# Features of a linear attention: folded weights against projection and 16-row matmuls on row tiles

## The edit

The folded weights are gone. Twice 128 rows of query and key weights are loaded so that a head's 16 query rows and 16 key rows lie on different tiles of 32 rows; two heads share a tile, and the projection is loaded into the same rows with zeros in the rows of the other head. Once per chunk `project` makes queries and keys of all heads with two full matmuls, ScalarE copies both banks (`copy_queries`), and for each head two matmuls of 32 rows make the features, the query on row tile 0 or 2 and the key on row tile 1 or 3. The chunk's projection takes a turn of its own in the rotation of the two bank pairs. Sixteen loads take the place of two in the prologue. The mask `blockmask` is only declared in another place.

```diff
-        pfold = sb("pfold", [P, 2 * H1, P])
+        wqk = sb("wqk", [P, 2, P])
+        pj = sb("pj", [P, 2, 2, P])
+        qk = sb("qk", [P, 2, 2, CW])
...
+        def head_tile(h, k):
+            return h // HG, 32 * (2 * (h % HG // 2) + k), h % 2
+
+        feature_order = [('project', 0)]
+        for n in range(H1 * CH):
+            if n % H1 == H1 - 1 and n // H1 + 1 < CH:
+                feature_order.append(('project', n // H1 + 1))
+            feature_order.append(('head', n))
+        feature_at = {e: m for m, e in enumerate(feature_order)}
+
+        def feature_banks(e):
+            at = 2 + 2 * (feature_at[e] % 2)
+            return slice(at, at + 2)
...
-            load(wqkv16[:, :, :], w_qkv_heads, fold_loaded)
-            load(proj_s[:, :, :], proj, fold_loaded)
+            sp.wait_ge(consts, 1)
+            for h in (0, 1, 2, 3):
+                for k in range(2):
+                    _, at, odd = head_tile(h, k)
+                    rows = slice(at + HD * odd, at + HD * odd + HD)
+                    load(wqkr[rows, :, :], w_qkv_heads[:, H1 * k + h:H1 * k + h + HG + 1:HG, :], fold_loaded)
+                    load(pj[rows, :, odd, :], proj[:, h:h + HG + 1:HG, :], fold_loaded)
...
+            link(pool.memset(pj[:, :, :, :], 0.0))
...
-                act.wait_ge(fold_mm, t + 1)
-                act.activation(pfold[:, 4 * t:4 * t + 4, :], ps[:, 5, :].rearrange("p (h f) -> p h f", h=4),
-                               ACT.Copy).then_inc(fold_ready, 1)
...
+            def copy_queries(t):
+                e = ('project', t)
+                act.wait_ge(f_mm, feature_at[e] + 1)
+                act.activation(qk[:, t % 2, :, :], ps[:, feature_banks(e), :], ACT.Copy).then_inc(qk_copied, 1)
...
-                for n in range(4 * t, 4 * t + 4):
-                    ins = mm(ps[:, 5, P * (n % 4):P * (n % 4) + P], wqkv16[:, n, :], proj_s[:, n % H1, :])
-                ins.then_inc(fold_mm, 1)
...
+            def feature_banks_free(e):
+                m = feature_at[e]
+                if m >= 2:
+                    what, n = feature_order[m - 2]
+                    pe.wait_ge(qk_copied if what == 'project' else f_ready, n + 1)
+
+            def project(t):
+                e = ('project', t)
+                pe.wait_ge(hT2_ready[0], t + 1)
+                feature_banks_free(e)
+                for g in range(2):
+                    ins = mm(ps[:, feature_banks(e).start + g, :], wqk[:, g, :],
+                             hT[:, 0, 1 + CW * t:1 + CW * t + CW])
+                ins.then_inc(f_mm, 1)
+
             def features(n):
+
                 t, h = n // H1, n % H1
+                e = ('head', n)
                 if h == 0:
-                    pe.wait_ge(hT2_ready[0], t + 1)
-                if n >= 2:
-                    pe.wait_ge(f_ready, n - 1)
+                    pe.wait_ge(qk_copied, t + 1)
+                feature_banks_free(e)
                 for k in range(2):
-                    ins = mm(ps[:, 2 + 2 * (n % 2) + k, :], pfold[:, H1 * k + h, :],
-                             hT[:, 0, 1 + CW * t:1 + CW * t + CW])
+                    g, at, odd = head_tile(h, k)
+                    ins = mm(ps[:, feature_banks(e).start + k, :], pj[at:at + 32, g, odd, :],
+                             qk[at:at + 32, t % 2, g, :])
                 ins.then_inc(f_mm, 1)
...
+            project(0)
             features(0)
             features(1)
             for t in range(CH + 2):
@@ -1580,6 +1628,8 @@
                     if n < H1 * CH:
                         block_scores(n)
                     if n + 2 < H1 * CH:
+                        if ('project', t + 1) in feature_at and h + 2 == H1 - 1:
+                            project(t + 1)
                         features(n + 2)
                     if 1 <= n <= H1 * CH:
                         block_values(n - 1)
```

More of the change, by code:

```diff
@@ L94, in adaln_two_layers @@
         causal = sb("causal", [P, P], BF16)
-        blockmask = sb("blockmask", [P, P])
         upto = sb("upto", [P, P], BF16)
@@ L124, in adaln_two_layers @@
         wvT = sb("wvT", [P, D])
-        pfold = sb("pfold", [P, 2 * H1, P])
+        blockmask = sb("blockmask", [P, P])
+        wqk = sb("wqk", [P, 2, P])
+        pj = sb("pj", [P, 2, 2, P])
+        qk = sb("qk", [P, 2, 2, CW])
         woutT = sb("woutT", [P, D])
@@ L154, in adaln_two_layers @@
         early = pT[:, :, :, :].rearrange("p a h s -> p (a h s)")
-        wqkv16 = early[0:HD, 0:3 * H1 * D].rearrange("p (h d) -> p h d", h=3 * H1)
-        proj_s = early[0:HD, 3 * H1 * D:4 * H1 * D].rearrange("p (h d) -> p h d", h=H1)
-        woutr = early[:, 4 * H1 * D:4 * H1 * D + D]
+        wqkr = early[:, 0:2 * D].rearrange("p (g d) -> p g d", g=2)
+        woutr = early[:, 2 * D:3 * D]
         eq9 = sb("eq9", [P, CT, NP])
@@ L255, in adaln_two_layers @@
         v2_ready = sem("v2_ready")
+        qk_copied = sem("qk_copied")
         f_mm = sem("f_mm")
@@ L734, in _, with exp_feature @@
                    .then_inc(ffn_copied, 1)
-            def exp_min(n):
-                act.wait_ge(f_mm, n + 1)
+            def copy_queries(t):
+                e = ('project', t)
+                act.wait_ge(f_mm, feature_at[e] + 1)
+                act.activation(qk[:, t % 2, :, :], ps[:, feature_banks(e), :], ACT.Copy).then_inc(qk_copied, 1)
+            def exp_feature(n):
+                e = ('head', n)
+                act.wait_ge(f_mm, feature_at[e] + 1)
                 if n >= 2:
@@ L742, in exp_min @@
                 eq_ = expq[:, n % 2, :, :]
-                link(act.activation(eq_, ps[:, 2 + 2 * (n % 2):4 + 2 * (n % 2), :], ACT.Relu, scale=-1.0))
+                link(act.activation(eq_, ps[:, feature_banks(e), :], ACT.Relu, scale=-1.0))
                 act.activation(eq_, eq_, ACT.Exp, scale=-1.0).then_inc(f_exp, 1)
@@ L761, in between @@
                     act.activation(gates[:, at, :], lg[:, at, :], ACT.Exp).then_inc(r_exped, 1)
-            exp_min(0)
-            exp_min(1)
+            copy_queries(0)
+            exp_feature(0)
+            exp_feature(1)
             for t in range(CH + 2):
                 for h in range(H1):
-                    if H1 * t + h + 2 < H1 * CH:
-                        exp_min(H1 * t + h + 2)
+                    n = H1 * t + h
+                    if n + 2 < H1 * CH:
+                        if ('project', t + 1) in feature_at and h + 2 == H1 - 1:
+                            copy_queries(t + 1)
+                        exp_feature(n + 2)
                     between(t, h)
@@ L885, in _ @@
             link(dve.scalar_tensor_tensor(gate[:, :, :], gsgn[:, :, :], -1.0, gabs[:, :, :], ALU.add, ALU.mult))
-            dve.wait_ge(fold_loaded, 16 * 7)
+            dve.wait_ge(fold_loaded, 16 * 21)
             dve.wait_ge(w_loaded, 16 * 4)
-            dve.wait_ge(fold_mm, 2 * H1 // 4 + 1)
+            dve.wait_ge(fold_mm, 1)
             dve.tensor_tensor(wog[:, :], wq[:, 3, :], gate[:, 0, :], ALU.mult).then_inc(fold_ready, 1)
             dve.tensor_copy(wvT[:, :], ps[:, 5, 0:P]).then_inc(fold_ready, 1)
+            dve.tensor_copy(wqk[:, :, :], ps[:, 5, 2 * P:4 * P].rearrange("p (g d) -> p g d", g=2))\
+               .then_inc(fold_ready, 1)
             dve.tensor_tensor(woutT[:, :], ps[:, 5, P:2 * P], gate[:, 2, :], ALU.mult).then_inc(fold_ready, 1)
@@ L1057, in feature @@
                     dve.wait_ge(s_mm, n - 1)
-                dve.scalar_tensor_tensor(feat[:, n % 2, :, :], ps[:, 2 + 2 * (n % 2):4 + 2 * (n % 2), :],
+                dve.scalar_tensor_tensor(feat[:, n % 2, :, :], ps[:, feature_banks(('head', n)), :],
                                          1.0, expq[:, n % 2, :, :], ALU.add, ALU.max).then_inc(f_ready, 1)
@@ L1285, in _ @@
             ins.then_inc(mod_mm, 1)
-            pe.wait_ge(fold_ready, CH)
+            pe.wait_ge(fold_loaded, 16 * 21)
+            for g in range(2):
+                pe.transpose(ps[:, 5, P * (2 + g):P * (3 + g)], wqkr[:, g, :], identf[:, :])
             pe.transpose(ps[:, 5, 0:P], wvrow[:, :], identf[:, :])
             pe.transpose(ps[:, 5, P:2 * P], woutr, identf[:, :]).then_inc(fold_mm, 1)
-            pe.wait_ge(fold_ready, 10)
+            pe.wait_ge(fold_ready, 7)
+            pe.wait_ge(v_ready, CH)
             def score_piece(a):
```

## The computation

```python
qkv = x @ w_qkv.T                      # x: 2048 x 128, after norm and modulation
q, k, v = jnp.split(qkv, 3, axis=-1)
...
qp = jax.nn.elu(jnp.einsum('bhcsd,hdf->bhcsf', q, proj)) + 1.0   # proj: 8 x 16 x 128
kp = jax.nn.elu(jnp.einsum('bhcsd,hdf->bhcsf', k, proj)) + 1.0
kv = jnp.einsum('bhcsf,bhcsd->bhcfd', kp, v)
num = jnp.einsum('bhcsf,bhcfd->bhcsd', qp, kv)
ksum = kp.sum(axis=3)
z = 1.0 / (jnp.einsum('bhcsf,bhcf->bhcs', qp, ksum) + 1e-08)
out = num * z[..., None]
```

## Baseline

| what | us |
|---|---|
| median of three runs | 831.98 |
| profiled execution, span | 831.3 |
| TensorE busy | 717.1 (86%) |
| VectorE busy | 601.5 (72%) |
| ScalarE busy | 435.9 (52%) |
| GpSimd busy | 151.7 (18%) |
| first start to last start of the matmuls of the features | 593.7 to 717.1 |
| first attention's first score starts | 54.12 |

### Its profile

One profiled execution on the slowest core, in us unless ns is written; L12 is line 12 of the kernel. 1 busy time (PEld: TensorE's weight loads), 2 busy tenths in 40 slices (PEclk: granted clock), 3 DMA queues, 4 the chain that ended last, 5 costly groups with the idle time before them and its releaser, 6 DMA issues.

```text
span 831.3 us, 12185 instructions
## 1 busy us (share of the span) xinstructions
PE 717.1 (86%) x4454; PEld 353.2 (42%) x4454; DVE 601.5 (72%) x1377; ACT 435.9 (52%) x827; POOL 151.7 (18%) x204
## 2 busy tenths in 40 slices
PE   5639989999999999999999999599799999832990
PEld 3512322233334333343333333345567777721780
DVE  6639889988888999888996753648795676750333
ACT  2501446576776666666667777233355556301530
POOL 5700000100003111010110112201130003254442
PEclk9855699999999999999999999889899999955995
DMA  5669600000430002500000000500000000002105
GB/s 129 151 120 135 161 1 1 1 2 1 59 57 2 2 1 40 76 1 1 2 2 0 2 1 1 227 1 1 1 1 1 1 2 27 11 16 66 32 27 165
DMA packets 30223, 31.66 MB, mean 38 GB/s; under 512 B 3892, under 2 KB 26492, under 8 KB 29892
## 3 DMA queue, kind: packets, MB, share of 16 engines
q1 hardware_dynamic: 28372, 28.35, 15.9%
q0 software_dynamic: 1792, 2.54, 1.0%
HBM read 20.64 MB, written 11.12 MB: 38 GB/s over the span
## 4 chain that ended last, share of the span: by engine, by line
PE 69%; DVE 19%; DMA 4%; issue 3%; ACT 2%; SPq 2%; POOL 1%; POOLq 0%; DVEq 0%; ACTq 0%
PE ps L1235 66%; DVE tmax L904 8%; SPq L373 2%; DMA QS<-qk_parts_dram 2%; DVE stats L801 1%; DVE KS L1058 1%; POOL slot_in_dram L595 1%; DVE nrm L815 1%; DVE QS L922 1%; PE ps L1326 1%; DMA KS<-picked_dram 1%; ACT pT L672 1%; DVE mv L806 1%; PE ps L1595 1%; DVE pT L1006 0%
## 5 line engine op out<-in xcount | busy, mean ns | idle before, releaser
L904 DVE TENSOR_REDUCE tmax<-ps 128x1 f32<-128x512 f32 (+3 forms) x640 | 349.1, 603 | 69.7 <-PE ps L1235 67.3
L672 ACT ACTIVATE pT<-ps 128x512 f32<-128x512 f32 (+3 forms) x640 | 298.5, 537 | 187.0 <-PE ps L1235 184.6
L1235 PE MATMUL ps<-KS,QS 96*128 96x512 bf16 (+3 forms) x640 | 228.3, 370 | 27.6 <-DMA QS<-qk_parts_dram 18.2
L1235 PE MATMUL ps<-QS,KS 104*128 104x512 bf16 (+3 forms) x640 | 221.8, 354 | 3.3 <-ACT pT L672 1.6
L1235 PE MATMUL ps<-pT,Vg 128*32 128x512 f32 (+3 forms) x1280 | 151.3, 545 | 0.4 <-ACT pT L672 0.2
L1235 PEld LDWEIGHTS ps<-KS,QS 96*128 96x128 bf16 x640 | 63.5, 99 | 178.8 <-DVE tmax L904 132.2
L573 POOL TENSOR_SCALAR_AFFINE_SELECT pT<-pT 128x512 f32<-128x512 f32 x64 | 40.8, 637 | 418.5 <-ACT pT L672 418.5
L1235 PEld LDWEIGHTS ps<-QS,KS 104*128 104x128 bf16 x640 | 62.6, 99 | 72.1 <-ACT pT L672 32.0
L1235 PE MATMUL ps<-hT,pfold 128*128 128x512 f32 x128 | 60.1, 592 | 0.0
L743 ACT ACTIVATE KS<-ps 128x1024 f32<-128x1024 f32 x32 | 32.8, 1024 | 51.3 <-PE ps L1235 51.3
L1235 PE MATMUL ps<-causal,identb 128*128 128x128 bf16 x256 | 59.7, 234 | 0.0
(11 more groups left out here) (200 smaller groups left out, 671.8 us busy)
## 6 DMA issues: line engine op xcount, KB each, us to landing
QS<-in_L_ffn_w_dram SPq DMA_DIRECT2D x2, 2048.0 KB, 10.1
KS<-qk_parts_dram SPq DMA_DIRECT2D x9, 384.0 KB
qk_parts_dram<-shared SPq DMA_DIRECT2D x24, 128.0 KB, 2.5
picked_dram<-zeros SPq DMA_DIRECT2D x1, 2048.0 KB, 22.3
KS<-picked_dram SPq DMA_DIRECT2D x8, 256.0 KB, 4.7
QS<-qk_parts_dram SPq DMA_DIRECT2D x6, 256.0 KB
slot_in_dram<-zeros SPq DMA_DIRECT2D x1, 1320.0 KB, 17.1
QS<-qk_parts_dram SPq DMA_DIRECT2D x3, 384.0 KB
```

Of the source, the lines that this page charges most:

```text
L672: act.activation(pT[:, u % 3, j, off:CW], ps[:, n % 3, off:CW], ACT.Exp, scale=SCALE)\
L904: dve.tensor_reduce(tmax[:, it % 2, HG * qi + j, kc:kc + 1], ps[:, 3 + a % 3, 0:w], AX.X, ALU.max).then_inc(a_maxed, 1)
L1235: return pe.matmul(o, lhsT, rhs, start=start, stop=stop, skip_group_check=True)
```

## A guess before measuring

TensorE was taken to set the second attention's pace, with VectorE full at 600 to 620 us. Gain of 6.4 us over 3.2 chunks, 2 us later start, 1 us gained at the head: about -5.5, so 826.5 us, range 818 to 838.

## Timing with the edit

The edit cost 1.9% of the run time.

The changed kernel takes 847.69 us (median of 4 runs, 842.96 to 852.15) against 831.85 us before (median of 4 runs): a ratio of 1.0187, 95% interval 1.0158 to 1.0216, so it is slower. Its runs lie in two pairs, 852.0 and 852.2 us at a mean granted TensorE clock of 0.886 and 0.885, and 843.0 and 843.4 us at 0.893 and 0.890; the runs of before have 0.915 to 0.921. The profiled execution spans 850.3 us (831.3 before).

What follows compares the result with a forecast made beforehand.

Steps and rivals of the forecast that it cites:

- That leaves 0.5 us a head, 4 us a chunk: Second attention, TensorE: features 1.7 us a head before, about 1.0 on row tiles plus 0.2 for shape changes, leaving 0.5.
- Overlap of row tiles: Second attention's feature matmuls: row tiles overlap as column tiles do, so a head's features take about 1.0 us.
- the two changes of shape: TensorE around each head's features: an estimated 0.2 us added for two changes of array shape.
- The gain of a chunk at the full clock: Second attention from 620 us on: 2.3 us a chunk on TensorE after 1.7 for projection, counted as 2 us.
- The first chunk: Second attention's first chunk: bound by VectorE, gains nothing and starts about 2 us later by projection and copy.
- The prologue: Kernel's head: sixteen folding matmuls and their four copies go, fourteen more loads are issued; 1 us gained.
- The way named to the other side: Second attention: one head's row tiles don't overlap, 0.4 us added for each of 26 heads, about 843 us; slower 0.21.

## Looking back

### Why the prediction was wrong

The forecast was 826.5 us, in 818 to 838, faster with a chance of 0.66; measured were 847.69 us, slower by 1.9%.

**The main cause.** The changed kernel is slower because its feature matmuls each use only 32 of the array's 128 rows, a head's two together 64, and with them the chip grants TensorE only 1.2 instead of 2.4 GHz for long stretches of the second attention. In the profiled run the granted clock is 0.50 from 600 to 628 us and again later, while TensorE is busy all the time; it was 1.00 throughout before. Shown by a change of the rows alone: the kernel before, with its feature matmuls cut to a part of their rows (the rest of each sum left out) and nothing else altered, takes 918.4 us with 32 rows and 869.5 us with 64, against 832 with 128. With feature matmuls of 32 rows on two row tiles as the one alteration of the kernel before, it takes 846.1 us. And with the changed kernel's feature matmuls padded by zeros to 128 rows, the clock stays at 1.00 from 600 to 720 us, and the time is 841.6 us although the features take 1.7 us a head again. That last kernel also shows the price of the rest of the change at the full clock: projection, copies and the later start cost about 9.5 us, which the row tiles had to earn back.

**The step that failed.** The forecast took 0.5 us off TensorE's work for each head ("That leaves 0.5 us a head, 4 us a chunk") and priced that and everything after it at the full clock that the kernel before shows, as if it would stay. It didn't: four feature records take 1.13 us at the full clock and 2.08 us at the low one, against 1.88 before, and all other matmuls slow down with them, the scores from 1.16 to 2.08 us. It was the change itself that moved the clock. The one way to a slower kernel that the forecast named was about overlap; the clock wasn't in it.

**Overlap of row tiles.** The forecast let two matmuls on different row tiles run side by side, from what column tiles do in the first attention, 1.06 us for eight records. It held: four records take 1.13 us, and the next instruction starts 1.05 us after their start. The Trainium skill says so too, in "TensorEngine Tiling (Array Packing)", section "Key Properties": tiles work independently, and a change of the tiling mode drains the engine. The trace agrees with the first, and what it has around the features fits the second. The features of a head start 1.72 us ahead of the next instruction before and 1.05 after, 0.67 us less, but the head's period shrinks only from 3.50 to 3.07 us, 0.43 us less. The other 0.24 us lie at the two changes of shape, 0.12 us each: from the start of the scores to that of the features it is 1.09 us instead of 0.97, and from the values to the next scores 0.93 instead of 0.81. The forecast had 0.2 us for both.

**The gain of a chunk at the full clock.** Forecast 2 us. The one chunk wholly at the full clock gained 1.2 us (31.16 against 32.39): eight times 0.43 less 1.7 for the projection would be 1.7, and most of the rest is TensorE waiting for VectorE's features, such as 0.61 us ahead of one head's scores. Right in its mechanism, somewhat too large.

**The first chunk.** A start about 2 us later was forecast. From the second attention's first matmul to the first scores it is 7.59 us instead of 5.34, so 2.25 us more. But VectorE didn't set the chunk's pace any longer: at half the clock TensorE was full, 20.00 of 20 us, and the chunk lost 11.3 us, counted from that first matmul. The forecast's term was too small even for the full clock: the kernel padded to 128 rows took 5.3 us more for this chunk than before, as it also holds the projection of the next one.

**The prologue.** A gain of 1 us was forecast for the folding matmuls and copies that go. The first attention's first score starts at 52.56 instead of 54.12 us, and the second attention 2.2 us earlier. That this is the folding's gain isn't shown: in the kernel padded to 128 rows, which doesn't fold either, the two come at 54.92 us and 0.6 us earlier. The last of the inputs' loads is issued by 19.2 us, ahead of the first store at 20.46 us.

**The way named to the other side.** The forecast gave 843 us if row tiles didn't overlap. The measured 847.7 us are near it by luck, as the reason is another one: they do overlap.

**What the clock took.** Had it held, the start and the first chunk would have cancelled out and the later chunks gained 1.2 us each; by an estimate from the chunk that stayed at the full clock that is 831.3 less two or three times 1.2, some 828 to 829 us. The kernel padded to 128 rows leads near: its 840.0 us less 0.43 us for each of 32 heads is 826 us. So the lower clock took, by these estimates, 21 to 24 us in the profiled run, and the rest of the forecast's sum, with errors that partly cancel, was near what the full clock would have given. The four timed runs differ by 9 us among themselves, where those of before differ by 2.4; the pair with the higher mean clock is the faster one.

The Trainium skill, in "TensorE: Matmul & The Clock Gate", section "Part 1: The HAM clock gate", says that the clock has two levels, that it is set by how busy TensorE has been recently, and that sustained work brings back the full one. The two levels are in these traces. As to the return the traces differ: TensorE had 20.00 of 20 busy us at 0.50 in the changed kernel, and in the kernel before with 32 rows it had 100 us without an idle moment, at 0.50 to 0.59 in each 20 us. There the measurement decides: being busy alone didn't bring the full clock back. In the changed kernel it came back twice from 600 to 720 us, both times within a chunk's projection and behind 5 us or more of matmuls on the whole array (at about 632 us, whole-array matmuls from 625.03 us on, and at about 666 us, from 659.70 us on).

### What to carry to other kernels

Two matmuls on two of the four row tiles overlapped here, and yet the kernel lost, because with only half of the array's rows at work the clock fell. Whether four matmuls on all four row tiles, two heads at once, would hold the clock, no run here shows. When matmuls on 32 or 64 rows make up a large part of a stretch bound by TensorE, read the granted clock of that stretch before believing in the gain; padding with zeros to 128 rows, or folding the weights as the kernel before does, may be the faster form; here they took 841.6 and 832 us against 847.7. Price a change at both levels of the clock, and give a chance to the lower one wherever it alters what the array does.

### What the runs showed of the hardware

- The granted clock depends on the rows that matmuls address, at the same schedule: 918, 869 and 832 us for 32, 64 and 128 rows. Rows that hold only zero weights count: with 112 of 128 rows at zero the clock stayed at 1.00.
- Being busy isn't enough: with 32 rows TensorE had 20.00 of 20 us in five stretches in a row, at 0.50 to 0.59. In the changed kernel the full clock came back twice from 600 to 720 us, each time while the projection ran, behind 5 us or more of matmuls on the whole array.
- Idle gaps have a part in when the clock falls but aren't its cause by themselves: a gap of 1.75 us was followed by a fall with 32 rows and by none with 128, with the gaps filled the fall came some 8 us later, and with row tiles in the kernel before the clock also fell at about 663 us, behind 10 us without a gap. In the changed kernel the same wait of 0.61 us, at the same place of two chunks, was followed by a fall at 655.68 us and by none at 691.31 us.
- Two row tiles writing to two banks overlap nearly in full (1.13 us for four records that take 1.88 one after another); changing to them and back to the whole array costs 0.24 us in all at the full clock.
